# Cross attention: value products of 256 columns, one in every step, in place of four of 512 columns per batch

## The edit

The values of a batch become eight jobs of 256 columns, and every step makes one for the next batch; batch 0 makes two in each of its steps, its own eight in steps 0 to 3 and those of batch 1 in steps 4 to 7. In step 4 the turned input now stands behind a value job. VectorE and ScalarE read 256 columns of a value job instead of 512. The context is split a batch further ahead: ScalarE writes the high part of context i + 2 at the end of step 7 of batch i, and GpSimd the low part of context i + 1 at the beginning of step 0 of batch i, ahead of the probabilities of that step. The weighing of values waits for the value jobs that it needs in every second step.

```diff
         def extra_jobs(g):
             i, j = g // PAIRS, g % PAIRS
-            names = [("v", 0, j)] if g < 4 else []
-            if i + 1 < B:
-                if j == 4:
-                    names.append(("xT", i + 1, 0))
-                elif j in (2, 3, 5, 6):
-                    names.append(("v", i + 1, (2, 3, 5, 6).index(j)))
+            if i == 0:
+                names = [("v", g // 4, 2 * (g % 4) + st) for st in range(ST)]
+            else:
+                names = [("v", i + 1, j)] if i + 1 < B else []
+            if j == 4 and i + 1 < B:
+                names.append(("xT", i + 1, 0))
             return names
...
-            return [v_sb[:, at % 2, k, n % 2, (n // 2) * 512:(n // 2 + 1) * 512] for k in (HI, LO)], 1 / WS
+            return [v_sb[:, at % 2, k, n % 2, (n // 2) * S:(n // 2 + 1) * S] for k in (HI, LO)], 1 / WS
+
+        def columns(name):
+            return S if name[0] == "v" else 2 * S
...
# GpSimd
-                if j == 1 and i + 1 < B:
+                if g == 1:
+                    ctx_low(1)
+                if j == 0 and 1 <= i < B - 1:
                     ctx_low(i + 1)
                 normalise_probs(g)
...
# VectorE
-                low_part(nc, dst[LO], shared[n % 2][:], dst[HI], scale).then_inc(jobs_free[n % 2], 1)
+                low_part(nc, dst[LO], shared[n % 2][:, 0:columns(name)], dst[HI], scale).then_inc(jobs_free[n % 2], 1)
...
# ScalarE
-                nc.scalar.activation(dst[HI], shared[n % 2][:], ACT.Copy, scale=scale).then_inc(jobs_high, 1)
+                nc.scalar.activation(dst[HI], shared[n % 2][:, 0:columns(name)], ACT.Copy, scale=scale).then_inc(jobs_high, 1)
...
-                    if j == 0 and i + 1 < B:
-                        ctx_high_part(i + 1)
+                    if g == 0:
+                        ctx_high_part(1)
+                    if j == PAIRS - 1 and i + 2 < B:
+                        ctx_high_part(i + 2)
...
# TensorE
             def project_v(i, n):
-                half, st = n // 2, n % 2
+                part, st = n // 2, n % 2
                 if i == 0 and st == 0:
-                    pe.wait_ge(w_split, 6 if half else 3)
+                    pe.wait_ge(w_split, 6 if part >= 2 else 3)
...
-                    mm = product(nc, shared[b][:], lambda k: ctx_sb[:, i % 2, k, c, st * P:(st + 1) * P],
-                                 lambda k: wv[:, k, c, half * 512:(half + 1) * 512], c == 0, c == DC - 1)
+                    mm = product(nc, shared[b][:, 0:S], lambda k: ctx_sb[:, i % 2, k, c, st * P:(st + 1) * P],
+                                 lambda k: wv[:, k, c, part * S:(part + 1) * S], c == 0, c == DC - 1)
...
             def weigh_values(g):
-                if j == 0:
-                    wait_split(("v", i, 1))
-                if j == 4:
-                    wait_split(("v", i, 3))
+                if j % 2 == 0:
+                    wait_split(("v", i, j + 1))
```

## The computation

```python
def xattn(q, k, v, attn_mask, Wq, Wk, Wv, Wo, num_heads):
    qh, kh, vh = proj_heads(q, Wq), proj_heads(k, Wk), proj_heads(v, Wv)
    scores = einsum('bhqd,bhkd->bhqk', qh, kh) + attn_mask
    probs = softmax(scores, axis=-1)
    ctx = einsum('bhqk,bhkd->bhqd', probs, vh)
    ctx = ctx.transpose(0, 2, 1, 3).reshape(b, s, -1)
    return einsum('bse,de->bsd', ctx, Wo)

x = x + tanh(g_xattn[0]) * xattn(layernorm(x), ctx_1024, ctx_1024, mask, Wq, Wk, Wv, Wo, 16)
x = x + tanh(g_ffn[0]) * expert_attention_and_ffn(x, ...)
```

## The kernel as it stood

| | before |
|---|---|
| time, median of 3 runs | 2991.36 us (2986.72 to 2996.13) |
| profiled execution, time | 2991.25 us |
| its span | 2989.5 us |
| TensorE matmul busy | 2838.9 us (95%) |
| VectorE busy | 2442.9 us (82%) |
| ScalarE busy | 1569.7 us (53%) |
| GpSimd busy | 1245.9 us (42%) |
| 250 to 400 us (cross attention): TensorE, VectorE, ScalarE, GpSimd busy | 145.79, 121.76, 119.33, 61.50 us of 150 |
| granted TensorE clock in that stretch | 1.00 of full speed |

### One profiled run, no edit

How to read it: one execution, slowest core, us unless ns; L and a number is a source line. 1 busy time by engine, 2 the same in 40 slices (tenths; PEclk the granted TensorE clock), 3 DMA queues, 4 the chain that set the end, 5 groups by cost and what they waited for, 6 DMA issues and landing times. The chain is left out here.

```text
span 2989.5 us, 59638 instructions
## 1 busy us (share of the span) xinstructions
PE 2838.9 (95%) x23361; PEld 1970.0 (66%) x23361; DVE 2442.9 (82%) x4174; ACT 1569.7 (53%) x3741; POOL 1245.9 (42%) x1407
## 2 busy tenths in 40 slices
PE   7999999998799999999999999999799999999998
PEld 4777777776355555555555555555688888888887
DVE  7888888887688888888888888887788888888886
ACT  6777777777344445444444444444334344343443
POOL 2443443443255555555555555556122122221222
PEclk9999999999899999999999999999899999999999
DMA  3111111110101101101000010103988788787882
GB/s 112 49 35 54 48 37 53 48 36 20 33 31 35 34 26 35 34 31 34 31 21 34 31 34 25 35 27 112 229 190 200 169 204 201 176 202 182 192 200 68
DMA packets 94872, 250.21 MB, mean 84 GB/s; under 512 B 10240, under 2 KB 55936, under 8 KB 78208
## 3 DMA queue, kind: packets, MB, share of 16 engines
q1 hardware_dynamic: 94592, 246.39, 32.2%
HBM read 210.70 MB, written 35.65 MB: 82 GB/s over the span
## 5 line engine op out<-in xcount | busy, mean ns | idle before, releaser
L111 PE MATMUL b_shared<-expert_weights,b_srcT 128*128 128x512 f16 (+1 forms) x4032 | 904.0, 376 | 53.3 <-DVE b_mixed L1084 39.9
L111 PEld LDWEIGHTS b_shared<-expert_weights,b_srcT 128*128 128x128 f16 x4032 | 378.7, 98 | 499.1 <-DVE b_mixed L1084 66.3
L111 PE MATMUL c_acc<-output_weights,c_scaled 128*128 128x256 f16 x4096 | 679.2, 273 | 0.0
L111 PE MATMUL c_acc<-expert_weights,c_scaled 128*128 128x256 f16 x2048 | 559.8, 273 | 4.4 <-DVE c_scaled L1624 4.4
L1736 ACT CAST c_scaled<-c_gated 128x1024 f16<-128x1024 f32 x256 | 259.1, 1012 | 497.4 <-DVE c_gated L1617 284.8
L925 POOL TENSOR_TENSOR b_partial<-b_mixed 128x512 f32<-128x512 f32 x256 | 369.7, 1445 | 240.2 <-DVE b_mixed L1084 225.7
L317 POOL TENSOR_SCALAR a_probs<-a_probs,a_inv_sum 128x256 f32<-128x256 f32 x512 | 257.7, 523 | 440.2 <-DVE a_inv_sum L380 440.2
L1223 ACT ACTIVATE b_probs<-b_pair,b_neg_max 128x256 f32<-128x256 f32 x512 | 239.2, 475 | 379.8 <-DVE b_neg_max L1091 379.8
L111 PEld LDWEIGHTS c_acc<-output_weights,c_scaled 128*128 128x128 f16 x4096 | 401.8, 98 | 48.9 <-issue 0.3
L1624 DVE TENSOR_TENSOR c_scaled<-c_gated,c_scaled 128x1024 f16<-128x1024 f32 x256 | 312.2, 1220 | 97.4 <-ACT c_scaled L1736 93.2
L1084 DVE TENSOR_TENSOR b_mixed<-b_shared,b_gate 128x512 f32<-128x512 f32 x512 | 344.3, 682 | 0.8 <-PE b_shared L111 0.8
(11 more groups left out here) (138 smaller groups left out, 4768.2 us busy)
## 6 DMA issues: line engine op xcount, KB each, us to landing
expert_weights<-gateT_scratch SPq DMA_DIRECT2D x256, 512.0 KB, 11.7
headsT_scratch<-b_headsT SPq DMA_DIRECT2D x64, 256.0 KB, 2.4
expert_weights<-headsT_scratch SPq DMA_DIRECT2D x32, 512.0 KB, 11.4
a_raw_next<-in_b_weights SPq DMA_DIRECT2D x16, 656.0 KB, 4.0
b_raw_next<-in_c_wo SPq DMA_DIRECT2D x16, 512.0 KB, 4.2
a_x_in<-in_x SPq DMA_DIRECT2D x16, 256.0 KB, 3.0
a_ctx_raw<-in_ctxT SPq DMA_DIRECT2D x16, 256.0 KB, 4.3
a_mask<-in_mask SPq DMA_DIRECT2D x16, 256.0 KB, 2.8
```

What stands on the lines that cost most here:

```text
L111: mm = nc.tensor.matmul(out, lhs(a), rhs(b), start=(first and n == 0), stop=(last and n == len(PASSES) - 1))
```

## Expected

The prediction took TensorE to bound cross attention. Per batch -1.4 + 1.3 + 0.5 = +0.4 us, 6 us over 14 batches, with about +4 us in batch 0, gave 3001 us, range 2984 to 3012.

## On the chip

Slower: a run takes 0.7% more time than it did.

| | before | changed |
|---|---|---|
| median of 4 runs | 2991.72 us (2986.72 to 2996.13) | 3012.93 us (3010.76 to 3013.94) |
| profiled execution, time | 2991.25 us | 3013.94 us |
| its span | 2989.5 us | 3012.1 us |
| first instruction of the second phase on TensorE | 755.2 us | 772.7 us |
| from there to the end of the span | 2234.3 us | 2239.4 us |

The changed kernel is slower: 1.007 times the time of before, with an interval of 1.0053 to 1.0088. Of the 22.6 us between the two spans, 17.5 us lie in cross attention and 5.1 us in the two phases behind it, whose code is the same.

The account below looks back on a forecast made before the run.

Parts of the forecast that it names:

- both new waits: Per batch, TensorE waits 1.3 us for a bank at the step 4 transpose and 0.5 us for the context's low part.
- The filled gaps: Cross attention: a small value group in every step covers TensorE's waits at the weighing of values, gaining 1.4 us per batch.
- The bank wait in later batches: Fifth step: the input's transpose, third on two banks, waits for VectorE's read of the query and key product, 1.3 us per batch.
- The prediction's way to a faster kernel: Smaller VectorE reads run early, bank wait shrinks to 0.4 us per batch, filled gaps win: 2982 us; chance of faster 0.16.
- The wait for the context: A batch's first value product waits for the context's low part, made by GpSimd behind the normalising of probabilities: 0.5 us.
- Batch 0: Two value products per step bring a bank wait of at least 0.8 us into all eight steps, two had it: about +4 us.
- The rival: Set for the experiments: eight 256-column products cost TensorE or VectorE more than four large; all undone, 2995 us or more; no chance given.

## Looking back

### Why the prediction was right in direction and too small

The changed kernel took 3012.93 us against 2991.72 us before, 1.007 times (1.0053 to 1.0088). It had been forecast as slower, at 3001 us with a range up to 3012 us. The direction and both new waits were foreseen; the loss was 21 us where about 10 us had been forecast. Three steps of the forecast failed. The wait for a PSUM bank was sized from the wrong step (1.3 us per batch forecast, 1.69 us measured). In batch 0, value products that the change moves into steps without slack were put at nothing (about 2.5 us). And nothing was forecast for the phases behind cross attention, which took 5.1 us longer from a cause that stays open.

A batch is eight steps, 0 to 7. In each, TensorE makes scores, query and key products, an output product and now one value product, then weighs values with the probabilities and turns the next probabilities; VectorE reads and splits the results behind it.

**The main cause is a wait of TensorE for a PSUM bank in step 4 of every batch.** Value products, query and key products and the transposes of the input share two banks in turn. With one value product in each step, step 4 has three such jobs, and the third, the transpose, has to wait until VectorE has read the first. The trace shows TensorE idle for 1.62 us there, and 1.69 us lost by the starts of its groups. With the transpose moved behind the weighing of values, and nothing else, the wait fell to 0.44 us, a batch from 45.36 to 44.43 us, and the kernel from 3012.93 to 2997.66 us. That a job isn't begun in a bank that another engine still reads is the program's own doing, and needed: the Trainium skill, "PSUM — Partial Sum Buffer", section "PSUM bank collisions raise a hardware error", says that the chip doesn't arbitrate between two engines in one bank, and that banks are to be guarded by semaphores. No run here shows such a collision.

**The filled gaps: right.** The prediction took the small products to cost TensorE no more than the large ones, and credited them with 1.4 us per batch for the waits of the weighing of values that they cover. The batch grew by 0.71 us and the two new waits cost 1.69 + 0.43 = 2.12 us, so by difference the gain was 1.41 us. The list of waits says the same: 9.4 us in 300 us of the kernel before, 1.4 us per batch, are gone from TensorE in the changed kernel. At the full granted clock (1.00 from 100 to 400 us) six products of 256 columns are followed by the next group 0.65 to 0.66 us after their start. The Trainium skill, "TensorE: Matmul & The Clock Gate", section "Back-to-back issue gap", gives the gap of a single isolated product as its columns over 2.4 GHz and 2.5 ns more, which by an estimate from that page makes 0.655 us for six; the trace agrees. For a stream of products with weight loads, as this is, the same section gives 131 ns for a product of 512 columns; here twelve of them took 2.69 us to the start of the next group (46.38 to 49.07 us, shown below), 224 ns each, and the measurement decides.

**The bank wait in later batches: the term that was mis-sized, 1.3 us forecast, 1.69 us measured.** The prediction saw the wait, but read VectorE's lateness from a row of step 7, where the query and key product was read 4.7 us after the step's scores began. The wait falls into step 4, and step 3 ends on VectorE with the splitting of the next phase's weights, 1.52 us. There the read ended at 333.68 us in the changed kernel, 5.26 us after the scores at 328.42 us; TensorE would have been at the transpose at 331.30 + 0.75 = 332.05 us. The kernel before has the same lateness in its own step 4 (TensorE's scores and VectorE's read, from its timeline):

```profile
317.85 0.83 PE L121 MATMUL a_score<-a_qkT 64*128 64x256 f16 x12
...
322.49 0.68 DVE L130 SCALAR_TENSOR_TENSOR a_qkT<-a_shared,a_qkT 128x512 f16<-128x512 f32 x1
```

The read ends at 323.17 us, 5.32 us after the scores; with the prediction's 3.4 us until TensorE is at the transpose that makes a wait of 1.9 us. So lateness has to be read from the step in which the wait will fall. That the splitting of the weights is what makes step 4 later than step 7 is read from the order of VectorE's work; no run moved it. The prediction's way to a faster kernel, smaller reads that let VectorE run early and a bank wait of only 0.4 us, failed with the same number: 5.26 us late against 5.32 us before. Its 2982 us wasn't the sum of its terms either: -1.4 + 0.4 + 0.5 = -0.5 us in 14 batches and +4 us for batch 0 make about 2988 us.

**The wait for the context: right, 0.5 us forecast, 0.43 us measured.** Each batch's first value product now needs a context whose low part GpSimd makes behind the probabilities. With the split one step earlier a batch took 44.92 us in place of 45.36 us, and the kernel 3005.05 us.

**Batch 0: +4 us forecast, about 7 us measured; the moved value products were put at nothing.** Two value products in each of its steps put the same bank wait into all eight. The prediction counted at least 0.8 us for each and took off two steps, 2 and 3, that had two value products before. The size of the waits in steps 4 to 7 was about right. The changed kernel in step 5 of batch 0 (timeline of TensorE):

```profile
62.92 0.82 PE L111 MATMUL a_shared<-a_weights,a_ctx 128*128 128x256 f16 x6
64.31 0.83 PE L111 MATMUL a_shared<-a_weights,a_ctx 128*128 128x256 f16 x6 [0.58 <-DVE a_qkT L130]
```

The second group starts 1.39 us behind the first, where 0.66 us is usual: 0.73 us lost, 2.9 us in four steps. Of the two steps taken off, the kernel before waits in step 2 (3.27 us; the changed one 3.50 us), but not in step 3. There it runs the twelve large products in one go, as its timeline shows, since the first six take until about 46.38 + 1.34 = 47.7 us and VectorE has read the bank at 46.82 + 0.68 = 47.50 us.

```profile
46.38 2.75 PE L111 MATMUL a_shared<-a_weights,a_ctx 128*128 128x512 f16 x12
...
46.82 0.68 DVE L130 SCALAR_TENSOR_TENSOR a_qkT<-a_shared,a_qkT 128x512 f16<-128x512 f32 x1
...
49.07 0.84 PE L614 MATMUL a_out<-a_probsT,a_v 128*64 128x256 f16 x12
```

The smaller the product, the earlier its successor asks for the bank.

What the forecast left out is work: the values of batch 1 now all stand in steps 4 to 7, half of them taken out of steps 2 and 3. From the scores of step 4 to the turning of the probabilities in step 7 the kernel before, and then the changed one (timeline of TensorE):

```profile
50.87 0.83 PE L121 MATMUL a_score<-a_qkT 64*128 64x256 f16 x12
...
58.68 1.46 PE L111 MATMUL a_shared<-a_weights,a_ctx 128*128 128x512 f16 x6
60.07 0.84 PE L614 MATMUL a_out<-a_probsT,a_v 128*64 128x256 f16 x12
...
72.08 1.09 PE L597 MATMUL a_turned<-ident,a_probs 128*128 128x128 f32 x8
```

```profile
52.41 0.83 PE L121 MATMUL a_score<-a_qkT 64*128 64x256 f16 x12
...
79.23 1.09 PE L604 MATMUL a_turned<-ident,a_probs 128*128 128x128 f32 x8
```

That is 21.21 us before and 26.82 us after, 5.6 us more. Eight value groups of 0.66 us in place of two of 1.39 us are 2.5 us of it, the four bank waits 2.9 us. Steps 0 to 3 got no shorter by the work taken out of them (step 4 begins 1.5 us later than before): TensorE waits there for VectorE, which is busy splitting the weights, up to 4.1 us at a time. Together batch 0 ends 7.2 us later (79.23 against 72.08 us). With batch 0 made as in the kernel before, which takes back waits and moved work at once, the kernel took 3002.14 us, 10.8 us less than the changed one; how the two share in it is read from the traces alone.

**The sum.** Forecast: 6 us in the later batches and 4 us in batch 0. The traces show 9.3 us in thirteen batches, 7.2 us in batch 0 and, on balance, 1.0 us in the rest of cross attention, together 17.5 us. The two phases behind it, whose code is untouched, took 2239.4 us against 2234.3 us in the two traces, and from 2233.8 to 2238.7 us in those of the four experiments. These 5.1 us aren't explained by anything here; whether the change has a part in them stays open. Value products of 256 columns don't bring them by themselves: the 2233.8 us are of the kernel that keeps them and takes back the three losses.

**The rival falls.** The rival was that eight products in place of four are too much for VectorE or TensorE; then undoing waits couldn't have brought the time under that of the kernel before. With the transpose behind the weighing of values, the context split a step earlier and batch 0 as before, but one value product of 256 columns in every step from batch 1 on, a batch took 44.00 us and the kernel 2983.01 us, 0.9979 times the kernel before (0.9969 to 0.9990). The terms add up to that batch: 44.65 us before, less 1.40 us of filled gaps, and the 0.44 us and 0.33 us of wait that are left at the transpose and at the weighing of values in step 4, make 44.02 us. VectorE pays for it, 424 ns for a read of 256 columns and 692 ns for one of 512, so 8 x 0.424 - 4 x 0.692 = 0.62 us more per batch, but off the path that sets the end. So the idea was sound, and the order of three jobs on two banks took back more than it gave.

### What to carry to other kernels

Where jobs take banks in turn, count the jobs of each step against the banks: one job more than banks in a single step ties the fast engine to the reader's lateness in that very step. Filling gaps evenly also moves the work next to them, so list what each moved job will wait for (a bank, an input made by a slow engine) and read the wait's size from the step where it will fall, with the long extra work of the step before. A wait may be got rid of by an order alone: the same transpose behind the next group of products, instead of ahead of it, gave 15.3 us. In a start or an end, where some steps have slack and some have none, look also at where moved work comes from: here it gave nothing back in the steps that waited anyway, and in the full steps it cost 2.5 us.

### What the runs showed of the hardware that was not expected

The first 50 us vary between executions of the same code, with TensorE's clock. The kernel before and the one with only batch 0 put back run the same program up to the first transpose behind the start; it came at 53.61 us in the one and at 51.64 us in the other. The difference of 1.97 us arises in two places, as the timeline of TensorE shows (start us, us, line, operation, count), of the kernel before and then of that other one:

```profile
17.14 1.48 PE L111 MATMUL a_shared<-a_ctx,a_weights 128*128 128x256 f16 x6
18.56 1.21 PE L121 MATMUL a_score<-a_qkT 64*128 64x256 f16 x12
...
41.63 1.87 PE L597 MATMUL a_turned<-ident,a_probs 128*128 128x128 f32 x8
43.43 0.83 PE L121 MATMUL a_score<-a_qkT 64*128 64x256 f16 x12
```

```profile
16.71 0.82 PE L111 MATMUL a_shared<-a_ctx,a_weights 128*128 128x256 f16 x6
17.46 0.83 PE L121 MATMUL a_score<-a_qkT 64*128 64x256 f16 x12
...
40.44 1.09 PE L608 MATMUL a_turned<-ident,a_probs 128*128 128x128 f32 x8
41.46 0.83 PE L121 MATMUL a_score<-a_qkT 64*128 64x256 f16 x12
```

By the first scores the one is 1.10 us behind: a group of six products took it 1.48 us, and the other 0.82 us. The rest comes where the probabilities are turned, in 1.87 us against 1.09 us. The stretch from 35 to 50 us (us, then busy us and instructions of PE, PEld, DVE, ACT, POOL, then clock, DMA share, GB/s), in the same order:

```profile
35.00:50.00 15.00, 12.43 (x82) 7.36 (x83) 9.02 (x22) 7.74 (x22) 3.51 (x8) 0.77 0.07 18
```

```profile
35.00:50.00 15.00, 13.36 (x105) 8.13 (x105) 10.15 (x23) 8.61 (x22) 3.67 (x8) 0.89 0.06 19
```

The granted clock was 0.77 of full speed on the mean of that stretch in one and 0.89 in the other; full speed is the upper of the two levels, 2.4 GHz, and the rest of the time was at 1.2 GHz. From 20 to 35 us it was the other way round, 1.00 and 0.89, but that hardly changed the distance, since TensorE next waited for VectorE in both: they come out of that wait at 37.57 and 36.64 us, 0.93 us apart. For the first 20 us the profile gives 1.00 for both, so that the slower products there are the clock's doing is taken from their durations alone. Two microseconds of a start are thus no effect of an edit.
